# Sixteen of forty embedding fields picked on chip by key and part, and the slot loop reordered by class

## The chip, the cores and the metric

One Trainium2 chip, eight NeuronCores, one program on all of them with each core on its own 256 of the 2048 rows of the batch. The metric is the device time of the slowest core in microseconds (us); a profiled execution also gives the span from the first to the last instruction of each core.

## The reference

Forty embedding fields per row (tables of 1000, 1250, 12500 or 125000 rows of 32 floats), a bilinear product for each of the 780 pairs of fields, and three dense layers.

```python
e = jnp.stack([tbl_0[ids[:, 0]], ..., tbl_39[ids[:, 39]]], axis=1)   # 2048 x 40 x 32
z = jnp.einsum('bke,kef,bkf->bk', e[:, I], W, e[:, J])              # all pairs I < J, W 780 x 32 x 32
h = jnp.concatenate([z, dense_ctx], axis=1)                          # 780 + 16
h = jnp.maximum(h @ W_top1 + b_top1, 0.0)                            # 796 -> 512
h = jnp.maximum(h @ W_top2 + b_top2, 0.0)                            # 512 -> 256
y = h @ W_top3                                                       # 256 -> 1
```

## The kernel before

A core's 256 rows are two tiles of 128. The fields are in groups of eight. Four groups (32 fields) are **gathered** from the tables in memory by GpSimd, one indirect DMA of 128 rows for each field and tile (L421, 64 in all): a round is the eight of one group and tile, and `pool.wait_ge(gathered[q - 1], 16 * GROUP)` (L417) holds a round back until all rows of the one before have landed. The fifth group, eight **hot** fields with tables of 1000 rows, is picked on chip: 32 comparisons on VectorE of the ids with row numbers (`hot_compare`, L763) give one-hot matrices, with which TensorE multiplies the tables (`hot_sources`, L468).

A number is carried as a high and a low half (fp32r), split by ScalarE (`split_high`, L627) and VectorE (`split_low`, L755). TensorE transposes the split rows (`sources`, L441), ScalarE copies them out, and DMAs on ScalarE's queue (L641, L642) duplicate them to the other half of the partitions, which gives the **sources** `et`. ScalarE also copies the rows as they are into `vt`, the fields that are **met** (`met_fields`, L650).

The 780 pairs stand in 25 **slots** of 1024 columns, in seven classes of four slots (one class has a single small slot). The loop runs over n, 25 slots of tile 0 and then 25 of tile 1. At slot n TensorE multiplies four sources with their weights into one of two PSUM buffers (`a_of`, L510), and VectorE multiplies that with the met fields into one of two product buffers `prod` (`multiply`, L806). When a class is complete, its products are summed over the 32 embedding columns by transposes that accumulate in PSUM (`sums_of`, L531), one per column. For some classes GpSimd (`add_slots`, L411) and VectorE (`add_parts`, L815) first add the upper half of the columns to the lower, so that 16 or 8 transposes do. ScalarE copies the sums (`copy_sums`, L673), and `top1`, `top2`, `top3` with `relu1`, `relu2` are the dense layers, for each tile when its classes are done. Where the pieces of a class stand in each engine's order is written out by hand (`HI_AT`, `T_AT`, `TOP1_AT` and the like).

The weights (24 slots of 128 partitions x 4 KB) are read in three chunks and split; SyncE's queue then copies the halves to all four quarters of the partitions with DMAs of 256 KB (`copies_of`, L345: 8, 16 and 16), and TensorE spreads the first four slots itself (`spread_weights`, L453).

Of the kernel before, what the change touches and what calls it, by code (L numbers as in the profile page):

```python
# [19 lines left out]
TILES = ROWS // P  # L20

HOT = (6, 23, 26, 30, 32, 34, 35, 39)
ORDER = [f for f in range(FIELDS) if f not in HOT] + list(HOT)
GROUP = 8
GATHERED = FIELDS - len(HOT)
GROUPS = GATHERED // GROUP
HOT_GROUP = GROUPS
RING = 2 * GROUP  # L30
ETS = 3


VOCAB, PARTS = 1000, 8
PAIRS = len(HOT) // 2

HALF_ROWS = [slice(len(HOT) * PARTS // 2 * i, len(HOT) * PARTS // 2 * (i + 1)) for i in range(2)]
HOT_RING = 3

V_AT = [0, GROUP, RING + GROUP, RING + 2 * GROUP]
V_HOT = [2 * (RING + GROUP), 2 * (RING + GROUP) + GROUP + 4]
V_ROW = V_HOT[-1] + GROUP + 4


# [4 lines left out]
SLOT_OF = ([(CROSS, HOT_GROUP, met, 0) for met in range(2)] + [(OWN, 0, a) for a in range(4)]  # L51
           + [(CROSS, HOT_GROUP, met, 0) for met in range(2, 4)]
           + [(CROSS, HOT_GROUP, met, 1) for met in range(4)]
           + [(CROSS, 2, met, a) for met in range(2) for a in range(2)]
           + [(CROSS, 3, met, a) for met in range(2) for a in range(2)]
           + [(OWN_S, HOT_GROUP, 0)]
           + [(OWN, 2, a) for a in range(4)])
SLOTS = len(SLOT_OF)
CLASSES = 7


SMALL = CLASSES - 2
SMALL_AT = 4 * SMALL
CLASS_OF = [(s + 3 * (s > SMALL_AT)) // 4 for s in range(SLOTS)]
CLASS_FIRST = [CLASS_OF.index(k) for k in range(CLASSES)]
CLASS_END = [SLOTS - 1 - CLASS_OF[::-1].index(k) for k in range(CLASSES)]
FULL = [k for k in range(CLASSES) if k != SMALL]
END = TILES * SLOTS


HALVED = {(0, 2), (0, 4), (0, 6)} | {(1, k) for k in FULL}
QUARTERED = {(1, k) for k in FULL[:-1]}

POOL_HALVED = [(0, 6)] + [(1, k) for k in FULL]
POOL_ADDS = [SLOTS * t + CLASS_FIRST[k] + i for t, k in POOL_HALVED for i in (1, 3)][:-1]

# [15 lines left out]
def column_of(s):  # L92

    return sum(len(met) for i in range(CLASS_FIRST[CLASS_OF[s]], s) for _, _, met in MET[i])
# [4 lines left out]
CLASS_ROWS = [112 if k == SMALL else sum(len(met) for s in range(SLOTS) if CLASS_OF[s] == k for _, _, met in MET[s])  # L99
              for k in range(CLASSES)]  # L100
assert sum(len(met) for x in MET for _, _, met in x) == FIELDS * (FIELDS - 1) // 2


PLACE = [SLOTS - 1 if s == SMALL_AT else s - (s > SMALL_AT) for s in range(SLOTS)]
W_AT = [SLOT * place for place in PLACE]
S_WIDTH = 28 * EMB
S_AT = W_AT[SMALL_AT]
W_ALL = S_AT + S_WIDTH
CHUNKS = 3
CHUNK = 2 * SLOT  # L110
# [12 lines left out]
HOT_V_PIECES = [range(2 * i, 2 * i + 2) for i in range(TILES * PAIRS)]
SMALL_LOW_AT = 2
CHUNK_C_AT = 6
CHUNK_C_LOW_AT = 9
TOP1_AT = [[26, 27, 30, 32, 33, 35, 36], [38, 40, 44, 46, 50, 53, 53]]
RELU1_AT = [40, 52]
TOP2_AT = [42, 53]
RELU2_AT = [43, 53]  # L130
TOP3_AT = [44, 54]
Y_AT = [45, 54]
QUARTER_AT = 3
LAST = 55


def class_at(n):
    return divmod(n, SLOTS)[0], CLASS_OF[n % SLOTS]


def addition(n):

    t, s = divmod(n, SLOTS)
    return t, CLASS_OF[s], slice(column_of(s - 1), column_of(s) + 4 * len(MET[s][0][2])), EMB // 2


def vector_adds(n):

    out = []
    before = n - 1  # L150
    if 0 <= before < END:
        t, k = class_at(before)
        if (t, k) in HALVED and before not in POOL_ADDS and (before - SLOTS * t - CLASS_FIRST[k]) % 2:
            out.append(addition(before))
    for t, k in sorted(QUARTERED):
        if n == SLOTS * t + CLASS_END[k] + QUARTER_AT:
            out.append((t, k, slice(0, CLASS_ROWS[k]), EMB // 4))
    return out


def vector_adds_until(t, k):

    adds = [x[:2] for n in range(LAST) for x in vector_adds(n)]
    return len(adds) - adds[::-1].index((t, k)) if (t, k) in adds else 0


def pool_adds_until(t, k):
    adds = [class_at(n) for n in POOL_ADDS]
    return len(adds) - adds[::-1].index((t, k)) if (t, k) in adds else 0


def parts_of(t, k):

    return 8 if k == SMALL else EMB // 4 if (t, k) in QUARTERED else EMB // 2 if (t, k) in HALVED else EMB


def sums_at(n):

    out = []
    for t in range(TILES):  # L180
        for k in range(CLASSES):
            count = parts_of(t, k)

            if k == SMALL:
                pieces, first = 1, 4 if t else 5
            elif (t, k) in QUARTERED:
                pieces, first = 1, 5
            elif (t, k) in HALVED:
                pieces, first = (1, 2) if t else (1, 4) if (t, k) in POOL_HALVED else (2, 3)
            else:  # L190
                pieces, first = 3, 2
            i = n - (SLOTS * t + CLASS_END[k] + first)
            if 0 <= i < pieces:
                out.append((t, k, range(count * i // pieces, count * (i + 1) // pieces), count))
    return out


def last_source(q):

    t, g = divmod(q, GROUPS)  # L200
    return SLOTS * t + max(s for s in range(SLOTS) if any(j // GROUP == g for j, _, _ in MET[s]))


def last_met(t, g):
    return SLOTS * t + max(s for s in range(SLOTS) if any(i // GROUP == g for _, _, met in MET[s] for i in met))


def first_uses(s):

    groups = [{j // GROUP for j, _, _ in x} for x in MET]  # L210
    meets = [{i // GROUP for _, _, met in x for i in met} for x in MET]
    return groups[s] - set().union(*groups[:s]), meets[s] - set().union(*meets[:s])


def build(nc, ids, ids_hot, tables, hot_tables, w, w_s, dense, w1, b1, w2, b2, w3, ident, rows, out):
    with ExitStack() as ctx:
        def sb(name, shape, dt=F32):
            return ctx.enter_context(nc.sbuf_tensor(name, shape, dt))

        def psum(name, shape):  # L220
            return ctx.enter_context(nc.psum_tensor(name, shape, F32))

        def sem(name):
            return ctx.enter_context(nc.semaphore(name))


        w_sb = sb("w_sb", [P, W_ALL])
# [86 lines left out]
        def layer1(t):  # L314

            return (h_ps, t_ps)[t]
# [90 lines left out]
        def _(pool):  # L407
# [17 lines left out]
            for n in POOL_ADDS:  # L425
                add_slots(n)
# [504 lines left out]
```

## Time and profile before

| | us |
|---|---|
| median of three runs | 181.92 |
| lowest and highest | 180.08, 186.48 |
| profiled execution | 181.15 |
| its span, slowest core (5) | 178.9 |
| its span, quickest core (1) | 170.9 |
| VectorE, TensorE, GpSimd busy, core 5 | 101.3, 107.8, 96.3 |

The page is that of the slowest core. Engines: PE is TensorE's matmuls, PEld its weight loads, DVE is VectorE, ACT ScalarE, POOL GpSimd, SP SyncE; a q behind a name is the engine's own instruction queue, as for DMAs that it issues. PEclk is the granted clock as a share of 2.4 GHz. "issue" is idle time for which the profile shows no wait, "remote" and "another core or an unknown queue" a wait whose end it can't place. A row in time begins with its start and its length; in brackets stand the idle time before it and what ended that.

### The profile page before, as it was taken

How to read it: one execution, taken by the hardware profiler on the slowest of the kernel's cores; microseconds unless marked ns; L12 is line 12 of the kernel's file. 1: busy time of each engine (PE TensorE's matmuls, PEld its weight loads, DVE VectorE, ACT ScalarE, POOL GpSimd, SP SyncE). 2: the span in 40 equal slices, each digit the busy share in tenths (PEclk: the TensorE clock that was granted, in tenths of full speed). 3: DMA queues.
4: the chain of work that ended last, by engine and by line, in shares of the span. 5: the costliest groups of instructions: out<-in, count | busy, mean ns of one | idle time of the engine just before them, and what ended most of it. 6: DMA issues, size and time to landing. Idle time of an engine off the chain costs nothing.

```text
span 178.9 us, 1920 instructions; the slowest of 8 cores (170.9 to 178.9 us)
## 1 busy us (share of the span) xinstructions
PE 107.8 (60%) x704; PEld 93.5 (52%) x704; DVE 101.3 (57%) x115; ACT 44.3 (25%) x86; POOL 96.3 (54%) x81
## 2 busy tenths in 40 slices
PE   0029912118198910707352379988988879698884
PEld 0026601107176900707331279976987868687783
DVE  1258851018379602012600298599989999989900
ACT  2246085025034014210000120502525202010122
POOL 2781068417806757757578088201877559465600
PEclk9999985555569995555555556999999999999999
DMA  6899999999996502100298978693100220000000
GB/s 137 258 315 244 209 231 211 230 224 222 212 188 204 143 11 57 29 11 11 44 215 209 241 168 186 188 356 80 34 0 0 62 60 0 4 0 0 0 0 4
DMA packets 11021, 22.36 MB, mean 125 GB/s; under 512 B 2946, under 2 KB 8228, under 8 KB 9220
## 3 DMA queue, kind: packets, MB, share of 16 engines
q1 hardware_dynamic: 4004, 18.49, 40.8%
q10 hardware_dynamic: 4960, 2.69, 6.9%
q0 software_dynamic: 2048, 1.05, 3.9%
q8 instruction: 6, 0.10, 0.2%
q14 instruction: 3, 0.02, 0.0%
HBM read 8.89 MB, written 0.00 MB: 50 GB/s over the span
## 4 chain that ended last, share of the span: by engine, by line
POOL 20%; DVE 19%; another core or an unknown queue 17%; DMA 15%; PE 14%; issue 11%; ACT 2%; DVEq 0%; ACTq 0%
POOL raw L421 16%; DMA raw<-tbl_d,ids_sb 14%; DVE prod L806 14%; PE a_ps L510 4%; POOL prod L411 4%; PE z_ps L531 4%; DVE prod L815 2%; PE o_ps L531 2%; PE h_ps L563 2%; PE t_ps L549 2%; DMA ids_sb<-ids_d 1%; DVE top_w L745 1%; DVE hl L755 1%; DVE prod_s L795 1%
## 5 line engine op out<-in xcount | busy, mean ns | idle before, releaser
L421 POOL DMA_INDIRECT raw<-tbl_d,ids_sb x64 | 64.8, 1013 | 48.1 <-DMA raw<-tbl_d,ids_sb 29.8
L806 DVE TENSOR_TENSOR prod<-a_ps,vt 128x1024 f32<-128x1024 f32 (+1 forms) x48 | 56.0, 1194 | 37.5 <-remote 34.5
L411 POOL TENSOR_TENSOR prod<-prod 128x1024 f32<-128x1024 f32 (+1 forms) x13 | 31.3, 2414 | 23.9 <-DVE prod L806 23.7
L510 PE MATMUL a_ps<-w_sb,et 128*128 128x256 f32 (+1 forms) x128 | 25.1, 326 | 8.1 <-issue 4.7
L510 PE MATMUL a_ps<-w_sb,et_hot 128*128 128x256 f32 (+2 forms) x80 | 16.7, 335 | 18.0 <-issue 13.3
L510 PEld LDWEIGHTS a_ps<-w_sb,et 128*128 128x128 f32 x128 | 19.4, 215 | 11.2 <-issue 5.4
L531 PE MATMUL o_ps<-id_sb,prod 128*128 128x128 f32 (+1 forms) x104 | 17.6, 317 | 11.1 <-issue 11.1
L510 PEld LDWEIGHTS a_ps<-w_sb,et_hot 128*128 128x128 f32 x80 | 12.7, 223 | 18.7 <-issue 18.3
L531 PEld LDWEIGHTS o_ps<-id_sb,prod 128*128 128x128 f32 (+1 forms) x104 | 14.1, 160 | 13.8 <-issue 13.8
L763 DVE TENSOR_SCALAR hot<-prod,rows_sb 128x512 fp32r<-128x512 int32 x32 | 13.8, 488 | 5.6 <-issue 4.6
L815 DVE TENSOR_TENSOR prod<-prod 128x1024 f32<-128x1024 f32 (+2 forms) x10 | 16.2, 1618 | 0.0
L441 PE MATMUL t_ps<-id_sb,hl 128*128 128x128 f32 x32 | 6.3, 333 | 14.8 <-DVE hl L755 10.3
L531 PE MATMUL z_ps<-id_sb,prod 128*128 128x128 f32 (+1 forms) x96 | 13.1, 286 | 1.8 <-issue 1.4
L453 PE MATMUL a_ps<-w_sb,et 128*128 128x512 f32 x16 | 5.4, 466 | 12.1 <-issue 12.1
L441 PEld LDWEIGHTS t_ps<-id_sb,hl 128*128 128x128 f32 x32 | 4.4, 169 | 15.7 <-DVE hl L755 15.7
L755 DVE TENSOR_TENSOR hl<-raw,hl 128x256 fp32r<-128x256 f32 x8 | 4.7, 582 | 13.7 <-ACT hl L627 11.3
L531 PEld LDWEIGHTS z_ps<-id_sb,prod 128*128 128x128 f32 (+1 forms) x96 | 11.2, 147 | 2.3 <-issue 1.6
L637 ACT ACTIVATE et<-t_ps 64x512 fp32r<-64x512 f32 x8 | 4.7, 585 | 29.2 <-remote 24.6
L453 PEld LDWEIGHTS a_ps<-w_sb,et 128*128 128x128 f32 x16 | 3.4, 236 | 12.6 <-issue 12.1
L650 ACT ACTIVATE vt<-raw 128x256 f32<-128x256 f32 x8 | 5.2, 653 | 13.7 <-DMA raw<-tbl_d,ids_sb 9.7
L673 ACT ACTIVATE zt<-z_ps 128x128 f32<-128x128 f32 (+2 forms) x7 | 1.9, 278 | 25.2 <-PE z_ps L531 19.5
L549 PE MATMUL h_ps<-zt,top_w 128*128 128x128 f32 (+1 forms) x56 | 7.4, 275 | 0.0
(50 smaller groups left out, 113.5 us busy)
## 6 DMA issues: line engine op xcount, KB each, us to landing
w_sb<-top_w SPq DMA_DIRECT2D x32, 256.0 KB
top_w<-w_d SPq DMA_DIRECT2D x2, 1024.0 KB, 18.9
w_sb<-w_sb SPq DMA_DIRECT2D x8, 256.0 KB, 9.4
et<-et ACTq DMA_DIRECT2D x16, 128.0 KB
top_w<-w_top_d SPq DMA_DIRECT2D x1, 1792.0 KB, 8.0
prod<-hot_tables_d SPq DMA_DIRECT2D x2, 512.0 KB, 5.1
prod<-w_d SPq DMA_DIRECT2D x1, 1024.0 KB, 8.0
prod<-ids_hot_d SPq DMA_DIRECT2D x2, 512.0 KB
```

The lines of the kernel that those rows point to most:

```text
L411: nc.gpsimd.tensor_tensor(*operands(addition(n)), ALU.add).then_inc(pool_added, 1)
L421: pool.indirect_dma_start(out=raw[:, q, i, :], out_offset=None, in_=tables[f], in_offset=bass.IndirectOffsetOnAxis(ap=ids_sb[:, t, f:f + 1 ...
L441: last = nc.tensor.transpose(t_ps[:, u, :], pair, id_sb[:])
L453: last = mm(a_ps[:, s % 2, 512 * half:512 * half + 512], to_rows.bitcast(F32R), of[:, at:at + 512].bitcast(F32R), start=i == 0, stop=i == 1)
L510: last = mm(a_ps[:, n % 2, column:column + width], of.bitcast(F32R), w_sb[:, at:at + width].bitcast(F32R), start=True, stop=True, skip_gro ...
L531: last = mm(sums(c, size), of[:, e, 0:size], id_sb[:], is_transpose=True, start=e == 0, stop=e == count - 1, skip_group_check=True)
L549: last = mm(layer1(t)[:, o, :], w1_sb[0:size, k, P * o:P * o + P], zt[0:size, k, :], start=k == 0 and o == 0, stop=k == CLASSES - 1, skip_ ...
L650: last = copy(vt[:, :, V_AT[g]:V_AT[g] + GROUP], of, ACT.Copy)
L755: tt(hl[:, :, 1, :].bitcast(F32R), raw[:, q], hl[:, :, 0, :], ALU.subtract).then_inc(l_split, 1)
L763: nc.vector.tensor_scalar(hot[:, unit % HOT_RING].bitcast(F32R), hot_ids[:, 2 * p:2 * p + 2], rows_sb[:, k:k + 1], None, ALU.is_equal).the ...
L806: tt(to.rearrange("p e (j i) -> p j e i", j=4), of, met, ALU.mult).then_inc(a_free, 1)
L815: tt(*operands(add), ALU.add).then_inc(vector_added, 1)
```

## The change

- Sixteen fields are hot now, in two groups: the eight of before with tables of 1000 rows in 8 parts, and eight with tables of 1250 rows in 10 parts. An id is a key (0 to 124) times the parts plus a part. VectorE computes keys and part masks (`keys`, `masks`); TensorE broadcasts the keys to all partitions (`spread_keys`), VectorE compares them with 0 to 127 (`compare`, 8 of two fields each), TensorE multiplies the one-hot keys with all parts of a table at once (`pick_rows`), VectorE masks (`mask_rows`), and transposes sum the parts (`sum_quad`). The result is split, put into `vt` (`hot_values`, `hot_met`) and, by matmuls, into the sources of all partitions (`hot_places`, `copy_hot`).
- Three groups are gathered: 48 indirect DMAs in six rounds, the two tiles of a group one after the other, each round in two halves, into a ring of three places. The wait for all rows of the round before stands ahead of each round. GpSimd also takes the low halves of the second group's tables, of four weight chunks and of the small slot.
- The loop runs over 14 units, a class and a tile each, so that both tiles of a class follow one another. The first units need hot groups alone. All sums go through one PSUM buffer; halving is in two additions a unit (11 on GpSimd, 5 on VectorE), no quarters.
- The splits are written twice side by side, so that the transposes give all partitions at once and the duplicating DMAs go.
- The weights come in six chunks, one per class; SyncE's queue copies each with 16 DMAs of 128 KB (96 in all), and TensorE spreads none.
- The top layers of tile 0 stand next to those of tile 1.

The core of the diff (of 621 lines taken out and 763 put in):

```diff
-HOT = (6, 23, 26, 30, 32, 34, 35, 39)
+HOT = ((6, 23, 26, 30, 32, 34, 35, 39), (0, 1, 3, 4, 8, 10, 14, 20))
+SLOT_OF = ([(OWN, 0, a) for a in range(4)]
+           + [(CROSS, g, 2, a) for g in (0, 1) for a in range(2)]
+           + [(CROSS, g, 3, a) for g in (0, 1) for a in range(2)]
+           + [(OWN, 2, a) for a in range(4)]
+           + [(CROSS, g, 4, a) for g in (0, 1) for a in range(2)]
+           + [(CROSS, g, 4, a) for g in (2, 3) for a in range(2)]
+           + [(OWN_S, 4, 0)])
+UNITS = [(0, 0), (0, 1), (1, 0), (1, 1), (2, 0), (2, 1), (3, 0), (3, 1), (4, 0), (5, 0), (4, 1), (5, 1),
+         (SMALL, 0), (SMALL, 1)]
+POOL_ADDS = [(4, 0), (5, 0), (6, 0), (7, 0), (8, 0), (8, 1), (9, 0), (9, 1), (10, 0), (10, 1), (11, 0)]
+VECTOR_ADDS = [(4, 1), (5, 1), (6, 1), (7, 1), (11, 1)]
...
 SyncE
+            sp.wait_ge(table_low_done[0], 2)
+            chunk(2)
+            chunk(3)
+            sp.wait_ge(w_low, 1)
+            copies_of(0)
             sp.wait_ge(w_low, 2)
+            copies_of(1)
+            ...
+            sp.dma_start(b1_sb[:], b1).then_inc(bias_in, 16)
...
 GpSimd
+                if q >= RAWS and not half:
+                    pool.wait_ge(l_split, q - RAWS + 1)
+                    pool.wait_ge(v_ready[2 + (q - RAWS) // TILES], (q - RAWS) % TILES + 1)
+                if q and not half:
                     pool.wait_ge(gathered[q - 1], 16 * GROUP)
...
+            gathers(0, 0)
+            gathers(0, 1)
+            table_low_of(0)
+            table_low_of(1)
+            gathers(1, 0)
+            gathers(1, 1)
+            ...
+            weights_low(2)
+            gathers(2, 0)
+            weights_low(3)
+            gathers(2, 1)
+            gathers(3, 0)
+            weights_low(4)
+            gathers(3, 1)
+            gathers(4, 0)
+            add(*POOL_ADDS[0])
+            gathers(4, 1)
+            weights_low(5)
+            add(*POOL_ADDS[1])
+            gathers(5, 0)
+            add(*POOL_ADDS[2])
+            gathers(5, 1)
+            for x in POOL_ADDS[3:]:
+                add(*x)
...
 TensorE, ahead of the loop
+            for i in range(GROUP):
+                spread_keys(i)
+            for x in range(4):
+                pick_rows(x)
+            sum_quad(0)
+            pick_rows(4)
+            pick_rows(5)
+            sum_quad(1)
+            pick_rows(6)
+            ...
+            pick_rows(9)
+            hot_values(0)
+            hot_places(0)
+            pick_rows(10)
+            pick_rows(11)
+            sum_quad(2)
+            sum_quad(3)
+            hot_places(1)
+            hot_values(1)
+            hot_places(2)
+            hot_places(3)
...
 ScalarE, ahead of the loop
+            copy_hot(3)
+            act.wait_ge(bias_in, 48)
...
 VectorE, ahead of the loop
+            keys()
+            masks()
+            for i in range(4):
+                compare(i)
             table_low_of(0)
+            weights_low(0)
+            for i in range(4, GROUP):
+                compare(i)
+            table_low_of(1)
+            for x in range(4):
+                mask_rows(x)
+            weights_low(1)
```

## Rows read from the trace of the kernel before

**Rows 1.** Spans and granted clocks of all cores.

```profile
core 1: 170.9 us, clock 0.870
...
core 5: 178.9 us, clock 0.800
```

**Rows 2.** The chain that ended last by line, cores 5 and 1.

```profile
by line: another core or an unknown queue 17.1%; POOL raw L421 16.2%; DMA raw<-tbl_d,ids_sb 13.9%; DVE prod L806 13.7%; issue 10.8%; PE a_ps L510 4.2%; POOL prod L411 4.0%; PE z_ps L531 3.5%; DVE prod L815 2.4%; PE o_ps L531 2.3%; PE h_ps L
...
by line: POOL raw L421 33.9%; DMA raw<-tbl_d,ids_sb 23.0%; issue 14.5%; POOL prod L411 6.7%; DVE prod L806 5.7%; PE z_ps L531 3.1%; PE o_ps L531 2.4%; PE h_ps L563 2.2%; PE t_ps L549 1.6%; PE a_ps L510 1.4%; DMA ids_sb<-ids_d 1.3%; DVE prod
```

**Rows 3.** GpSimd on core 1 in time: start, length, idle before.

```profile
3.23 1.09 POOL L421 DMA_INDIRECT raw<-tbl_d,ids_sb  x1 [2.78 <-DMA ids_sb<-ids_d]
...
23.42 0.99 POOL L421 DMA_INDIRECT raw<-tbl_d,ids_sb  x1 [9.46 <-DMA raw<-tbl_d,ids_sb]
...
60.60 0.94 POOL L421 DMA_INDIRECT raw<-tbl_d,ids_sb  x1 [0.27 <-issue]
...
65.93 0.94 POOL L421 DMA_INDIRECT raw<-tbl_d,ids_sb  x1 [1.96 <-DMA raw<-tbl_d,ids_sb]
...
107.99 0.94 POOL L421 DMA_INDIRECT raw<-tbl_d,ids_sb  x1 [3.86 <-DMA raw<-tbl_d,ids_sb]
```

**Rows 4.** Waits of core 5, longest first: total, times, longest.

```profile
DVE prod L806 <- remote: 34.5, 5, 13.8
```

**Rows 5.** Core 5 in time, VectorE's first and last of the stretch.

```profile
120.11 1.15 DVE L795 TENSOR_TENSOR prod_s<-a_ps,vt 128x512 f32<-128x512 f32 x2
...
166.26 2.08 DVE L806 TENSOR_TENSOR prod<-a_ps,vt 128x896 f32<-128x896 f32 x2
```

**Rows 6.** Core 5 windows: busy PE, PEld, DVE, ACT, POOL; PEclk, DMA, GB/s.

```profile
20.00:40.00 20.00, 5.15 (x23) 2.98 (x22) 5.54 (x11) 7.03 (x11) 9.05 (x9) 0.63 1.00 219
...
103.00:110.00 7.00, 6.10 (x27) 5.94 (x28) 7.00 (x8) 0.86 (x3) 5.65 (x6) 0.50 0.88 188
...
120.00:168.40 48.40, 41.15 (x327) 37.46 (x327) 46.73 (x42) 11.73 (x29) 31.08 (x13) 1.00 0.12 27
```

**Rows 7.** DMA issues of core 5 in time.

```profile
1.20 0.46 ACTq L694 DMA_DIRECT2D rows_sb<-rows_d  x1
...
27.04 21.15 SPq L345 DMA_DIRECT2D w_sb<-top_w  x16
...
45.47 1.46 ACTq L642 DMA_DIRECT2D et<-et  x1
...
69.26 0.62 ACTq L641 DMA_DIRECT2D et<-et  x1
```

**Rows 8.** DMA issues of core 5: KB each, us to landing.

```profile
rows_sb<-rows_d ACTq DMA_DIRECT2D x1, 4.0 KB, 5.4
b_sb<-b_top_d SPq DMA_DIRECT2D x1, 2.0 KB, 8.1
```

**Rows 9.** Groups by shape, core 5: busy us, mean ns.

```profile
L806 DVE TENSOR_TENSOR prod<-a_ps,vt 128x1024 f32<-128x1024 f32 x40 | 47.7, 1216 | 36.7 <-remote 34.5 <-issue 1.3 <-PE a_ps L510 0.6
L411 POOL TENSOR_TENSOR prod<-prod 128x1024 f32<-128x1024 f32 x11 | 27.1, 2470 | 23.5 <-DVE prod L806 23.3
...
L763 DVE TENSOR_SCALAR hot<-prod,rows_sb 128x512 fp32r<-128x512 int32 x32 | 13.8, 488 | 5.6 <-issue 4.6 <-PE o_ps L468 1.0
...
L815 DVE TENSOR_TENSOR prod<-prod 128x1024 f32<-128x1024 f32 x8 | 12.6, 1573 | 0.0
...
L823 DVE TENSOR_TENSOR pick_sb<-id_sb 128x32 fp32r<-128x32 f32 x1 | 0.2, 181 | 0.0
```

**Rows 10.** TensorE's weight loads on core 5 in time.

```profile
72.38 2.08 PEld L531 LDWEIGHTS o_ps<-id_sb,prod 128*120 128x120 f32 x10
...
103.09 0.93 PEld L510 LDWEIGHTS a_ps<-w_sb,et 128*128 128x128 f32 x4 [0.69 <-DVE prod L806]
...
131.17 1.77 PEld L531 LDWEIGHTS z_ps<-id_sb,prod 128*120 128x120 f32 x16
...
156.94 1.02 PEld L510 LDWEIGHTS a_ps<-w_sb,et 128*128 128x128 f32 x8
```

More of the change, by code:

```diff
@@ L58 @@
 SLOTS = len(SLOT_OF)
 CLASSES = 7
[L62 to L75, printed above, removed]
+SMALL = 6
@@ L177, in sums_at @@
+WEIGHTS_AT = {4: 4, 17: 5}
+TOP1_AT = [28, 29, 30, 31, 32, 33, 35, 37, 41, 45, 49, 51, 51, 52]
+RELU1_AT = [51, 52]
+TOP2_AT = [52, 53]
+TOP3_AT = [53, 54]
+LAST = 55
 def sums_at(n):
     out = []
[L180 to L194, printed above, removed]
@@ L195, in sums_at @@
-    return out
[L198 to L212, printed above, removed]
@@ L215, in build @@
-def build(nc, ids, ids_hot, tables, hot_tables, w, w_s, dense, w1, b1, w2, b2, w3, ident, rows, out):
+    for u, (k, t) in enumerate(UNITS):
+        if k == SMALL:
+            count, pieces, first = 8, 1, 1 + (1 - t)
+        elif u in HALVED:
+            count, pieces, first = EMB // 2, 1, 4 if (u, 1) in POOL_ADDS else 3
+        else:
+            count, pieces, first = EMB, 3, 2
+        i = n - (UNIT_END[u] + first)
+        if 0 <= i < pieces:
+            out.append((u, range(count * i // pieces, count * (i + 1) // pieces), count))
@@ L305, in build @@
         z_read = sem("z_read")
+        top1_done = [sem(f"top1_done{t}") for t in range(TILES)]
         dense_in = sem("dense_in")
@@ new lines, in sum_quad @@
+            def sum_quad(d):
+                g = d // 2
+                pe.wait_ge(masked, (2, 4, 8, 12)[d])
+                if d == 2:
+                    pe.wait_ge(hot_low, 1)
+                of = quads[d % 2][:, 0:4 * TILES * PARTS[g] * EMB].rearrange(
+                    "p (t s x) -> p t s x", t=TILES, x=P)
+                for t in range(TILES):
+                    at = ROWS * (d % 2) + P * t
+                    for s in range(PARTS[g]):
+                        last = mm(h_ps[:, at:at + P], of[:, t, s, :], id_sb[:], is_transpose=True,
+                                  start=s == 0, stop=s == PARTS[g] - 1, skip_group_check=True)
+                last.then_inc(quad_summed, 1)
@@ new lines, in hot_places @@
+            def hot_places(d):
+                r = A_PS_ORDER.index(("places", d))
+                if d == 0:
+                    pe.wait_ge(places_ready, 1)
+                a_ps_left(r)
+                pe.wait_ge(hot_low, d // 2 + 1)
+                for i in range(4):
+                    for part, of in enumerate((high_hot, low_hot)):
+                        last = mm(a_ps[:, r % 2, ROWS * i:ROWS * i + ROWS],
+                                  places[:, i, part:part + 4, :].rearrange("p r c -> p (r c)").bitcast(F32R),
+                                  of[:, ROWS * (d % 2):ROWS * (d % 2) + ROWS].bitcast(F32R),
+                                  start=part == 0, stop=part == 1, skip_group_check=True)
+                last.then_inc(hot_placed, 1)
@@ L485, in a_of, with sources @@
+            def sources(q, half):
+                pe.wait_ge(l_split, q + 1)
+                if q or half:
+                    pe.wait_ge(e_copied, 2 * q + half)
+                for u in range(4):
+                    of = hl[:, 4 * half + u].rearrange("p a s e -> p (a s e)")
+                    last = nc.tensor.transpose(t_ps[:, u, :], of, id_sb[:])
+                last.then_inc(e_transposed, 1)
             def a_of(n):
-                t, s = divmod(n, SLOTS)
+                u, k, t, i = STREAM[n]
+                s = 4 * k + i
@@ L703, in _ @@
+            split_hot(1)
             copy_hot(1)
[L704 to L735 removed]
```

1001 lines of the change are left out of this document (525 added, 476 removed).

## The prediction

> **What bounds the kernel now.** I read the spans of all cores first [rows 1]: 170.9 to 178.9 us, so a cause that one core shows alone explains 8 us at most. Then the chain that ended last, on the slowest core and on the quickest [rows 2]. On core 1 over half of it is the gather line and the landing of its rows; with the issue gaps it is 71%. Its GpSimd rows say how [rows 3]: a group of eight gathers starts when the rows of the group before have landed, and the eighth starts at 107.99: (107.99 - 3.23) / 7 = 15.0 us a round. Issuing eight takes 9.7 us (0.94 plus 0.27 each); the rest is landing, 9.46 us beside the first loads, 1.96 to 3.86 in the rounds from the fifth on. On core 5 VectorE stood 34.5 us for something that the profile can't name [rows 4], much of it while the other cores wait for rows.
>
> Behind the last gathers comes the second bound. From 120.11 us, where VectorE starts slot 20, to 168.34, where it ends slot 49, thirty slots take 48.2 us, 1.61 us each [rows 5]. There VectorE is busy 46.73 of 48.4 us and TensorE 41.15, at a granted clock of 1.00 [rows 6]. That is the slot loop's pace once rows and weights are there. 10.6 us of tail follow to the end of the span.
>
> **The gathers.** 64 become 48, six rounds in place of eight: 2 x 15.0 = 30.0 us off that queue. More counts: the first eight slots need hot fields alone, the third group of fields is first met at slot 8, the fourth at 16, the fifth at 32. At 15.0 us a round from 3.2 us the third group's two tiles are in at 33, the fourth's at 63. The wait for all of a group's rows is there before and after. So the gathers no longer decide when the loop starts; the on-chip pick does, and I sum from there.
>
> **Start of the loop, S.** The pick is a chain through VectorE and TensorE.
> - Constants: the row-number load is issued at 1.20 [rows 7] and takes 5.4 us [rows 8]; its successor is in at 6.6.
> - Keys and masks: 13 small VectorE operations, eight of them waited for before the next. Unseen here; between 0.18 us (32 wide) and 0.49 (512 wide) [rows 9], 2.3 to 6.4 us; most are 16 to 32 wide, and the waits add, so 4. Now 10.6.
> - Eight compares of 512 elements, out of PSUM now: 0.49 from SBUF, half of a 1024-wide product from PSUM 0.61 [rows 9]; at 0.6, 4.8. Two subtractions 1024 wide stand between them, taken at the product's 1.22: first pick at 17.9. A third subtraction ends at 19.1.
> - Four masked products of 1.22: 24.0. TensorE, one ahead, ends pick 3 near 23.
> - From there it is TensorE's: 32 pick matmuls (eight of four), 32 placing matmuls, 72 part-summing and 16 value transposes. At clock 1.00 a transpose goes at 1.77 / 16 = 0.11 and a 256-wide matmul at 1.02 / 8 = 0.13, taken as 0.14 since the picks are 320 wide; at 0.50 they take 2.08 / 10 = 0.21 and 0.93 / 4 = 0.23 [rows 10]. So 88 x 0.11 + 64 x 0.14 = 18.6 us, or 88 x 0.21 + 64 x 0.235 = 33.5. Three handovers to ScalarE and VectorE and back, with copies of 0.6 to 1.0, stand in TensorE's order: about 5, an estimate from those widths.
> - S is 23 + 18.6 + 5 = 46.6 to 23 + 33.5 + 5 = 61.5.
>
> A second chain ends at nearly the same place. SyncE loads 3.4 MB, waits for the subtraction that ends at 19.1, loads 1.0 MB and issues 32 copies of 128 KB, 4.2 MB. At 219 GB/s [rows 6] these 5.2 MB take 24 us: 43. The bias loads are queued behind them, such a load took 8.1 us to land [rows 8], and ScalarE enters the loop only when they are in: 52 with the issues before them. I take S = 52, inside the pick's bounds and at the end of this chain.
>
> **The loop.** 50 slots still. VectorE: 48 products of 1.2, the small two of 1.2, five halving additions of 1.57 [rows 9], six splits 512 wide of 0.65 (between the compare's 0.49 and the product's 1.22): 72 us. TensorE: 208 matmuls of 0.13, 272 summing and 48 splitting transposes of 0.11, twelve first-layer groups of eight at 0.13: 75. Neither can go below 75, and they alternate on two PSUM buffers, so the measured pace decides: 50 x 1.61 = 80.5 us; bounds 75 and 88 (a tenth over). GpSimd has eleven additions of 2.47 [rows 9] and, new, two table subtractions (1280 wide, 3.1), four weight subtractions of 2.47 and a small one. The first ones lie in the landing waits of the first two rounds and cost nothing; without that cover each moves every later round by its length. The later ones stand between half rounds, and an addition of 2.47 ahead of the fifth round's second half is itself queued behind the product of slot 17; that round's rows are due only at slot 32. ScalarE trades 16 half-high copies and 16 DMA issues on its queue for 12 full copies.
>
> **The tail.** Both tiles now go through the top layers at the end. To the 10.6 us come a second layer 2 (16 matmuls, 2.1), its relus, and a result DMA for which the second result waits: about 5.4, so 16, bounds 12 and 18.
>
> **The sum.** 52 + 80.5 + 16 = 148.5 us. The start was laid out from unhindered rows and the time is the slowest core's, so half of the 8 us of [rows 1] is added: 152.5. The profiled execution took 181.15 us for a span of 178.9; 2.25 lie outside: 154.8. The median of the runs shown, 181.92, is 0.8 above it: 155.6, forecast 156 us, 14% less. Ends: 46.6 + 75 + 12 + 0 + 3 = 137, and 61.5 + 88 + 18 + 4 + 3 = 175.
>
> **Rivals.** Half clock through the pick. For it: core 5 was granted 0.50, the lower level of 1.2 GHz, from 103 to 110 us although TensorE was busy 6.10 of 7 us there, and 0.63 from 20 to 40 us [rows 6]; the pick follows 10 us of thin work. Against it: as busy a TensorE held 1.00 for 48 us [rows 6]. S = 62, time 166 us. The Trainium skill (TensorE: Matmul & The Clock Gate, section on the clock gate) states that the lower clock is the default and activity lifts it; the trace agrees with both, and leaves open how soon.
>
> The gather queue still decides. Its order is tied to the loop: the fourth round waits for the first one's split (its buffer has three places), at S + 4.5; then come six half rounds of 4.9, two subtractions, two additions and three landings. With 4 us each the last rows are in at S + 56; with the 9.46 of [rows 3] at S + 73, and the ten slots that follow, 16 us, end at S + 89 against S + 80.5: 164 us. For it: copies fill the DMA engines until about 100 us. Against it: landings of 1.96 to 3.86 later on [rows 3].
>
> The other side: the weight copies become the bound. 40 copies of 256 KB become 96 of 128 KB, as TensorE spreads none any more. Sixteen of 256 KB took 21.15 us in a full queue, 1.32 each; 128 KB on ScalarE's queue took 0.62, and 1.46 when crowded [rows 7]. If a copy costs by its count, 1.32 us, a class takes 21 us, and with 30 us before and between them the sixth is in at 30 + 96 x 1.32 = 157; its slots, from 36 on, then take 14 x 1.61 + 16 = 38.5: span 195, 197 us, slower. At 0.65 it is in at 92, ahead of slot 36 at S + 58 = 110. It begins to decide at 0.83 us a copy, and turns the change slower at 1.16. 256 KB in 1.32 us is 198 GB/s, near what the engines move anyway [rows 6], so I take it for a price of bytes. The Trainium skill (DMA: Bandwidth & Descriptors, section on the anatomy of one DMA) has about 2.0 us fixed per DMA, and in its bandwidth section advises transfers of 1 MiB. Paid in a row that is an estimate of 96 x 2.3 = 221 us by that page; the 0.62 us rows show such costs overlapping, and the measurement decides.
>
> That the change doesn't do what it says, with rows still awaited before slot 0, would leave about 180; slot 0 needs no gathered row.
>
> **How the numbers follow.** Forecast, 148 to 163 us: 0.56. Half clock, 166: 0.16. Gather queue, 164: 0.11. A start as quick as its rows, 141: 0.09. Copies by count, 197: 0.04. Two of the slow cases at once, near 180: 0.04. Two in a hundred of the time, 3.6 us, are about what a measurement can tell. Faster 0.92, same 0.04, slower 0.04. The range 141 to 173 takes in the two slow cases of one cause and leaves out the rest.
>
> **What would show it.** After: no chain through gathers; first product at 48 to 56 us; 1.5 to 1.75 us a slot; 9 to 11 us for the copies of a class; a tail near 16. Wrong if TensorE is granted 0.50 between 25 and 50 us, if a copy takes over 0.83 us, if VectorE waits for rows after slot 32, or if unnamed stalls like those of [rows 4] fall into the pick, where no other wait hides them.

## The result, and the profile after

The changed kernel takes 160.49 us (median of ten runs, 158.54 to 162.05), the kernel before beside it 180.29 us: a ratio of 0.887, 95% interval 0.882 to 0.892. The forecast was 156 us, range 141 to 173. The profiled execution took 159.93 us for a span of 158.1, so 1.8 us lie outside.

The spans and clocks of all cores, which answer [rows 1]:

```profile
core 0: 148.9 us, clock 0.977
core 1: 147.3 us, clock 0.964
core 2: 149.4 us, clock 0.965
core 3: 146.9 us, clock 0.965
core 4: 154.6 us, clock 0.956
core 5: 158.1 us, clock 0.935
core 6: 157.2 us, clock 0.967
core 7: 154.4 us, clock 0.978
die 0 (median of its cores): 148.1 us, clock 0.965
die 1 (median of its cores): 155.9 us, clock 0.962
```

The quickest core lost 24 us, the slowest 21. The two dies differ by 8 us; in all 12 executions that were recorded die 1 is the longer (156.1 against 147.7 us as means of four cores). One die is longer by such an amount in most executions of this program, and which one changes with the chip; so below a variant is judged by the cores of its undisturbed die where its median hangs on the other.

The chain that ended last by line, cores 1 and 5, against [rows 2]:

```profile
by line: POOL raw L397 21.8%; DMA raw<-tbl_d,ids_sb 11.2%; issue 10.0%; PE z_ps L594 9.3%; DMA top_w<-hot_tables_d 8.0%; PE a_ps L571 6.2%; POOL top_w L409 4.9%; POOL w_sb L404 4.6%; PE h_ps L614 4.2%; POOL prod L413 3.9%; PE o_ps L614 3.1%
...
by line: PE z_ps L594 15.9%; PE a_ps L571 10.8%; issue 10.2%; another core or an unknown queue 10.1%; DVE prod L950 6.5%; POOL raw L397 5.6%; POOL prod L413 4.5%; PE h_ps L614 3.5%; PE t_ps L550 2.9%; PE o_ps L614 2.9%; DMA top_w<-w_d 2.3%;
```

On core 1 the chain as the profile draws it still runs through GpSimd from 16.7 to 97 us, but gathers, landing and issue hold 43% of it, where they held 71%. On core 5 the gathers are a side matter, and 10.1% is a wait that the profile can't name.

VectorE's first product, slot 20 and last small product, cores 1 and 5 (start, length, idle before); they answer [rows 5]:

```profile
46.55 3.35 DVE L950 TENSOR_TENSOR prod<-a_ps,vt 128x1024 f32<-128x1024 f32 x3 [4.00 <-PE a_ps L571]
...
78.75 1.22 DVE L950 TENSOR_TENSOR prod<-a_ps,vt 128x1024 f32<-128x1024 f32 x1 [3.15 <-ACT vt L721]
...
133.86 1.18 DVE L939 TENSOR_TENSOR prod<-a_ps,vt 128x512 f32<-128x512 f32 x2 [2.13 <-issue]
```

```profile
58.14 3.35 DVE L950 TENSOR_TENSOR prod<-a_ps,vt 128x1024 f32<-128x1024 f32 x3 [6.31 <-PE a_ps L571]
...
144.65 1.18 DVE L939 TENSOR_TENSOR prod<-a_ps,vt 128x512 f32<-128x512 f32 x2 [2.13 <-issue]
```

So core 1 is 46.55 of start, 88.5 of loop (to 135.04) and 12.3 of tail; core 5 is 58.14, 87.7 and 12.3. Between these two the loops agree and the start differs; over all cores the first products start at 45.5 to 46.8 us on die 0 and 54.8 to 58.1 on die 1, and the loops take 88.5 to 90.9 and 87.2 to 87.7 us.

Where core 5 lost it: ScalarE and VectorE in time, then two windows.

```profile
34.85 0.60 ACT L732 ACTIVATE w_sb<-h_ps 128x512 fp32r<-128x512 f32 x1 [9.16 <-remote]
...
41.46 1.03 ACT L737 ACTIVATE et<-a_ps 128x1024 fp32r<-128x1024 f32 x1 [5.07 <-issue]
...
50.51 0.60 ACT L732 ACTIVATE w_sb<-h_ps 128x512 fp32r<-128x512 f32 x1 [6.92 <-remote]
```

```profile
34.91 1.55 DVE L902 TENSOR_TENSOR prod<-a_ps,prod 128x640 f32<-128x640 f32 x2 [6.87 <-remote]
```

```profile
36.00:40.00 4.00, 4.00 (x17) 3.96 (x18) 2.71 (x4) 0.39 (x1) 3.31 (x4) 0.50 1.02 235
52.00:56.00 4.00, 4.00 (x20) 4.00 (x20) 0.00 (x0) 1.08 (x4) 0.00 (x0) 0.50 1.03 214
```

Those that ended near 34.9 waited for sums and picks that TensorE had ended by 29.2 us, and went on within 0.06 us of each other. Core 1 has the same copies at 28.96 (idle 0.83) and 41.23. These are stalls of the kind of [rows 4], now in the pick; all four cores of die 1 have them, no core of die 0. Behind them TensorE was granted 0.50, its lower level of 1.2 GHz, where the cores of die 0 have 1.00 from 32 to 48 us. The matmuls that core 1 did in 3.2 us (from 30.51, and again from 42.60) took core 5 5.4 and 5.2 (from 35.88 and 51.89). So of the 11.6 us by which core 5 starts its loop later, an estimate of 4 is the clock and the rest the stalls.

Windows of core 1 (busy PE, PEld, DVE, ACT, POOL; granted clock, DMA share, GB/s), the loop's two first stretches and its last, for [rows 6]:

```profile
46.50:78.70 32.20, 28.04 (x237) 26.76 (x236) 24.88 (x23) 10.51 (x21) 19.29 (x18) 1.00 0.81 197
78.70:98.00 19.30, 14.23 (x92) 13.17 (x92) 16.44 (x14) 3.15 (x8) 17.17 (x13) 0.82 0.87 222
98.00:135.10 37.10, 34.10 (x276) 32.76 (x276) 27.52 (x27) 5.88 (x14) 23.03 (x12) 0.95 0.18 54
```

Twenty slots in 32.2 us, 1.61 each, of which the last 3.15 are the wait of slot 20 shown above; nine in 19.3, 2.14 each, with TensorE busy three quarters; twenty-one in 37.1, 1.77 each, with TensorE busy 92%.

The sixteen copies of the last class on SyncE of core 1, against [rows 7]:

```profile
88.05 10.15 SPq L318 DMA_DIRECT2D w_sb<-top_w  x16
```

They were issued 0.63 us apart, 128 KB each.

### The profile page after: what moved, and what is told of

The parts are those of the page before. It is cut to its first block, busy times and chain, and to the rows that moved or that the text cites. A ratio compares the mean times of both kernels' runs of the same rounds, so it can differ in the third digit from the quotient of the medians.

```text
span 158.1 us, 2268 instructions; the slowest of 8 cores (146.9 to 158.1 us)
## 1 busy us (share of the span) xinstructions
PE 120.7 (76%) x880; PEld 112.3 (71%) x880; DVE 96.9 (61%) x104; ACT 42.5 (27%) x80; POOL 94.0 (59%) x70
## 4 chain that ended last, share of the span: by engine, by line
PE 45%; DVE 12%; POOL 11%; issue 10%; another core or an unknown queue 10%; ACT 5%; DMA 4%; SPq 1%; DVEq 0%; ACTq 0%
PE z_ps L594 16%; PE a_ps L571 11%; DVE prod L950 7%; POOL raw L397 6%; POOL prod L413 5%; PE h_ps L614 4%; PE t_ps L550 3%; PE o_ps L614 3%; DMA top_w<-w_d 2%; PE a_ps L536 2%; DMA prod<-ids_row_d 2%; DVE w_sb L876 2%; PE z_ps L458 2%; DVE et L872 1%
## 5 line engine op out<-in xcount | busy, mean ns | idle before, releaser
L397 POOL DMA_INDIRECT raw<-tbl_d,ids_sb x48 | 49.0, 1021 | 30.5 <-DVE hl L911 13.2
L571 PE MATMUL a_ps<-w_sb,et 128*128 128x256 f32 (+3 forms) x208 | 36.7, 306 | 4.5 <-DVE prod L950 3.3
L594 PE MATMUL z_ps<-id_sb,prod 128*128 128x128 f32 (+2 forms) x272 | 35.1, 281 | 5.2 <-issue 4.2
L594 PEld LDWEIGHTS z_ps<-id_sb,prod 128*128 128x128 f32 (+2 forms) x272 | 31.4, 143 | 6.2 <-issue 5.6
L571 PEld LDWEIGHTS a_ps<-w_sb,et 128*128 128x128 f32 x208 | 28.5, 197 | 7.1 <-DVE prod L950 5.2
L413 POOL TENSOR_TENSOR prod<-prod 128x1024 f32<-128x1024 f32 x11 | 26.5, 2416 | 10.8 <-DVE prod L950 10.6
L902 DVE TENSOR_TENSOR prod<-a_ps,prod 128x640 f32<-128x640 f32 (+1 forms) x12 | 11.2, 953 | 11.3 <-remote 6.9
L495 PEld LDWEIGHTS a_ps<-w_sb,et 128*128 128x128 f32 x32 | 7.6, 238 | 9.7 <-issue 9.6
L954 DVE TENSOR_TENSOR prod<-prod 128x1024 f32<-128x1024 f32 (+1 forms) x5 | 8.4, 1687 | 0.0
L511 PE MATMUL h_ps<-id_sb,prod 128*128 128x128 f32 x72 | 8.3, 272 | 0.0
L511 PEld LDWEIGHTS h_ps<-id_sb,prod 128*128 128x128 f32 x72 | 8.0, 141 | 0.0
L497 PEld LDWEIGHTS a_ps<-w_sb,et 128*128 128x128 f32 x32 | 7.7, 241 | 0.0
```

Source lines behind the costliest of these rows:

```text
L397: pool.indirect_dma_start(out=raw[:, q % RAWS, i, :], out_offset=None, in_=tables[f], in_offset=bass.IndirectOffsetOnAxis(ap=ids_sb[:, t, ...
L413: nc.gpsimd.tensor_tensor(*operands(u, h), ALU.add).then_inc(pool_added, 1)
L495: mm(to, keys, high.bitcast(F32R), start=True, stop=False, skip_group_check=True)
L497: last = mm(to, keys, low.bitcast(F32R), start=False, stop=True, skip_group_check=True)
L511: last = mm(h_ps[:, at:at + P], of[:, t, s, :], id_sb[:], is_transpose=True, start=s == 0, stop=s == PARTS[g] - 1, skip_group_check=True)
L571: last = mm(a_ps[:, n % 2, column:column + width], of.bitcast(F32R), w_sb[:, at:at + width].bitcast(F32R), start=True, stop=True, skip_gro ...
```

## The experiments

Theory A: the gather rounds bound the kernel before. Theory B: in the changed kernel GpSimd's queue sets what the quick cores still take. Theory C: the unnamed stalls come from DMA queues full of weight copies. Theory D, formed after the third run: they happen while row gathers are in flight. Theory E: TensorE's matmuls set the loop.

**Two rounds of the kernel before cut short.**

```diff
-                    pool.wait_ge(gathered[q - 1], 16 * GROUP)
+                    pool.wait_ge(gathered[q - 1], 32 if q - 1 in (6, 7) else 16 * GROUP)
+                if q in (6, 7):
+                    pool.dma_start(raw[:, q, 1:, :], w[0, :, 0:224]...).then_inc(gathered[q], 16)
-                for i in range(GROUP):
+                for i in range(1 if q in (6, 7) else GROUP):
```

> The kernel before, with its last two gather rounds cut from eight row gathers to one and an ordinary load (the seven other fields of those rounds are not looked up, their places hold other numbers). Theory A, the rounds bound the kernel before: each cut round loses seven issues of 1.21 us, 8.5 us, and a part of its landing, so the last round ends 14 to 20 us earlier and the time falls from 180 to 160 to 166 us. Rival, the slot loop or the weight copies would have come next at once: the time falls by less than 5 us, to 175 or more.

178.7 us, beside 182.73 for the kernel before. By the median the rival wins; the cores say otherwise. In the profiled execution seven of eight ended at 160.3 to 163.5 us, where the cores of the kernel before on this chip have a median of 173.9, and the eighth alone is late:

```profile
core 2: 162.7 us, clock 0.874
core 3: 177.3 us, clock 0.856
core 4: 161.3 us, clock 0.873
```

Core 3 stood in unnamed waits of 6 to 9 us between 66 and 90 us. On core 1 the last round started at 104.0, where [rows 3] has 107.99 and seven more issues behind it, and the chain still ran through gathers (28.5% issue, 20.7% landing). In the other three executions cores 1 and 3 are late, up to 184.8 us, and the other six end at 158.6 to 165.8. So theory A holds on six cores or seven, at 11 us, below the 14 to 20 expected; the metric, the slowest core, hid it.

**No wait for the round before.**

```diff
-                if q and not half:
-                    pool.wait_ge(gathered[q - 1], 16 * GROUP)
```

> The changed kernel without GpSimd's wait for the rows of the round before; the ring of three buffers still holds it back. Theory B, GpSimd's queue with its landing waits sets the pace behind slot 20: on the cores that have such waits (10.6 us on core 1) the last product moves 5 to 8 us forward, the spans of cores 0 to 3 go from 147-149 to 140-143 us; cores 4 to 7, whose rounds waited little, gain 0 to 3 us, so the time is 156 to 160 us. Rival, the pace of the loop is that of VectorE and TensorE themselves: no core gains over 2 us. Rival, the wait kept the transfers apart: without it landings grow and the time is 160 to 164 us.

166.65 us. The undisturbed die (here die 1) ended at 146.1 us as a mean of four cores, 1.6 less than the 147.7 above, not 5 to 8. Theory B keeps the sign at most, and by this mean the first rival, no gain over 2 us, is what came: the one kernel that ran twice on two chips (146.7 and 146.1, below) differs by 0.6 in it. The other die got longer, 162.6 as a mean; in the trace two half rounds ran together without the wait, 69.6 to 79.0 us on core 1, and VectorE stood 6.5 us there in an unnamed wait.

**The copies of two classes behind the pick.**

```diff
+            sp.wait_ge(hot_placed, 4)
             sp.wait_ge(w_low, 1)
             copies_of(0)
```

> The changed kernel with the weight copies of the first two classes held back until the pick has ended. Theory C, the unnamed stalls in the pick on cores 4 to 7 come from the full DMA queues: they vanish, the pick ends on all cores at 42 to 46 us, the first product waits 15 us for its copies and starts near 60 on all cores, spans agree within 3 us and the time is 163 to 169 us. Rival, the stalls belong to those cores whatever the queues hold: the pick ends there at 54 to 58 us, their first product starts near 70, and the time is 174 us or more.

181.58 us, the rival's number, but for another reason in part: the first products (63.9 to 67.7 us on the late die) came before the 70 that it named, and the loops took 97 to 103 us on all cores. On core 4, of the quick die, TensorE stood 12.21 us ahead of slot 0 for the copies, and 11.46 us later, as ScalarE waited for the bias loads queued behind them until 73.03. So the time settles nothing between the two; the stalls do. Core 1, in a stretch in which the DMA engines were 9% busy:

```profile
24.00:32.00 8.00, 4.12 (x33) 3.85 (x31) 3.44 (x6) 1.54 (x2) 6.59 (x7) 1.00 0.09 15
```

```profile
29.08 0.60 ACT L733 ACTIVATE w_sb<-h_ps 128x512 fp32r<-128x512 f32 x1 [5.17 <-remote]
...
31.29 0.82 DVE L903 TENSOR_TENSOR prod<-a_ps,prod 128x640 f32<-128x640 f32 x1 [4.55 <-remote]
```

The stalls are there without the copies, shorter than the 9.16 and 6.87 of core 5 above, on all cores of one die, and this time it is die 0. Theory C falls. What ran in that stretch was GpSimd's second round, 21.4 to 31.6 us.

**Table subtractions on VectorE.**

```diff
             gathers(0, 1)
-            table_low_of(0)
-            table_low_of(1)
             gathers(1, 0)
...
                 mask_rows(x)
+                if x in (0, 2):
+                    table_low_of(2 + x // 2)
```

> The changed kernel with the two table subtractions of GpSimd (6.8 us in its queue) done by VectorE between the first masks. Theory B: GpSimd's second round starts 7 us sooner and everything behind it in that queue; cores 0 to 3 lose 3 to 6 us of span, to 142-145 us; VectorE's second subtraction, 3.1 us beside GpSimd's, falls to 1.2 to 1.5, its two new ones cost about 1.5 each. The slowest cores gain 0 to 3 us: 157 to 161 us. Rival, the pick through VectorE sets the start on every core: first products start 1 to 3 us later, and the time is 161 to 164 us.

154.01 us. VectorE's second subtraction fell as expected:

```profile
17.36 1.22 DVE L874 TENSOR_TENSOR w_sb<-top_w,w_sb 128x1024 fp32r<-128x1024 f32 x1
20.82 1.48 DVE L874 TENSOR_TENSOR w_sb<-top_w,w_sb 128x1280 fp32r<-128x1280 f32 x1
24.48 1.48 DVE L874 TENSOR_TENSOR w_sb<-top_w,w_sb 128x1280 fp32r<-128x1280 f32 x1
```

In the changed kernel the first of these took 3.18 us on core 1, beside GpSimd's 6.77. The gain came from elsewhere than theory B had it: the undisturbed die gained 1.0 us (146.7), the disturbed one 5.4 (150.7 against 156.1), since its first products moved from 55-58 to 48-51 us. On core 1 the second round is now issued from 18.9 to 31.5 us, ahead of the places in the pick that had stalled until 35. ScalarE's first copy of the pick still falls into that batch, at 29.79 us, and was not late (3.48 us idle, 3.39 on core 7 of the quick die): a batch doesn't always bring a stall. What is left is waits of up to 7.08 us beside the third round.

**The second round behind the pick.**

```diff
-            gathers(1, 0)
-            gathers(1, 1)
             pool.wait_ge(w_s_high, 1)
...
             weights_low(2)
-            gathers(2, 0)
             weights_low(3)
+            pool.wait_ge(hot_placed, 4)
+            gathers(1, 0)
+            gathers(1, 1)
+            gathers(2, 0)
             gathers(2, 1)
```

> The changed kernel with GpSimd's second round of gathers, and all behind it, held back until the pick has ended; its weight subtractions go ahead of them. Theory D, the unnamed stalls happen only while row gathers are in flight: no unnamed wait of VectorE or ScalarE is left between 20 us and the first product, which starts at 43 to 48 us on all eight cores (in the changed kernel 46 on one die, 55 to 58 on the other). The rows of the later groups come some 15 to 20 us later, so slots from 12 on wait for them, and the time is 156 to 166 us. Rival, the stalls belong to these instructions on a disturbed die whatever GpSimd does: first products stay at 54 to 58 us on one die and the time is 167 to 174 us.

168.25 us. First products start at 45.6 to 47.9 us on all eight cores, with the copies in place: the DMA engines of core 5 were 100% busy from 20 to 30 us and VectorE 9.20 of 10.

```profile
20.00:30.00 10.00, 8.84 (x65) 8.22 (x64) 9.20 (x10) 3.73 (x5) 6.66 (x4) 1.00 1.00 246
```

No unnamed wait is left in the pick. They came back in the loop, with the gathers; core 5's VectorE, and GpSimd's first and last issue of the second and third round:

```profile
57.34 1.23 DVE L951 TENSOR_TENSOR prod<-a_ps,vt 128x1024 f32<-128x1024 f32 x1 [5.29 <-remote]
71.42 2.22 DVE L951 TENSOR_TENSOR prod<-a_ps,vt 128x896 f32<-128x896 f32 x2 [6.81 <-remote]
```

```profile
45.30 0.95 POOL L397 DMA_INDIRECT raw<-tbl_d,ids_sb  x1 [14.01 <-PE a_ps L537]
53.81 0.94 POOL L397 DMA_INDIRECT raw<-tbl_d,ids_sb  x1 [0.27 <-issue]
59.43 0.94 POOL L397 DMA_INDIRECT raw<-tbl_d,ids_sb  x1 [4.67 <-DMA raw<-tbl_d,ids_sb]
68.13 0.95 POOL L397 DMA_INDIRECT raw<-tbl_d,ids_sb  x1 [0.27 <-issue]
```

With the run that held the copies back this is the cross: copies away and gathers there, stalls; copies there and gathers away, none. The time is 2 us above what was expected and in the rival's range, but the rival's sign, first products at 54 to 58 us on one die, did not come: the loops took 104 to 107 us, up to 19 more, as they waited for the later rows.

**GpSimd's and ScalarE's orders**, on the kernel with the tables on VectorE.

```diff
-WEIGHTS_AT = {4: 4, 17: 5}
+WEIGHTS_AT = {4: 4, 18: 5}
...
             gathers(4, 1)
+            add(*POOL_ADDS[1])
             weights_low(5)
-            add(*POOL_ADDS[1])
-            gathers(5, 0)
             add(*POOL_ADDS[2])
+            gathers(5, 0)
+            add(*POOL_ADDS[3])
             gathers(5, 1)
```

> The kernel with the table subtractions on VectorE, in which also GpSimd makes each halving addition ahead of the weight subtraction or the half round that stood before it, and ScalarE copies the rows met by slot 20 before it waits for the buffer of the last weights. Theory B, what GpSimd's and ScalarE's orders make late sets the pace behind slot 20: the last thirty slots take 50 to 53 us in place of 54 to 60, and the time is 149 to 152 us. Rival, the thirty slots are bound by TensorE and VectorE: no core gains over 1 us there and the time stays at 153 to 155 us.

158.41 us, beyond both ranges. On its undisturbed cores 0 to 3 the last thirty slots, from the start of slot 20, took 55.0 to 61.5 us; the quick cores of two traces of the kernel without the new orders have 55.6 to 61.1 and 56.2 to 57.4. So the orders gained nothing there, as the rival says; the late die (152.6 us as a mean, where that kernel has 150.7) makes the time.

**The second round in two halves**, on the kernel above.

```diff
             gathers(1, 0)
-            gathers(1, 1)
             pool.wait_ge(w_s_high, 1)
...
             weights_low(2)
-            gathers(2, 0)
+            gathers(1, 1)
             weights_low(3)
+            gathers(2, 0)
             gathers(2, 1)
```

> The kernel with the corrected orders, in which the second round of gathers is also issued in two halves with GpSimd's subtractions between them. Theory D: an unnamed stall lasts until the rows in flight have landed, so the ones in the pick become shorter, no core's first product is later than 50 us, and the time is 147 to 151 us. Rival, the length of a batch doesn't matter: first products as in the kernel with the corrected orders and the same time within 1 us; the rows of the second round come 5 us later, which costs nothing before slot 12 or up to 3 us if they are late.

165.75 us: a miss. The stalls at 18 to 36 us are gone, but the edit joined the halves of the third round into one batch, and the stall in that batch became the longest of all; core 5's ScalarE, and GpSimd's first and last issue of the batch:

```profile
54.34 0.60 ACT L731 ACTIVATE w_sb<-h_ps 128x512 fp32r<-128x512 f32 x1 [12.15 <-remote]
```

```profile
42.05 0.96 POOL L397 DMA_INDIRECT raw<-tbl_d,ids_sb  x1 [3.23 <-DMA raw<-tbl_d,ids_sb]
...
50.56 0.94 POOL L397 DMA_INDIRECT raw<-tbl_d,ids_sb  x1 [0.27 <-issue]
```

It begins with the batch and ends 2.8 us behind its last issue. The quick die lost too: its first products start at 51.2 to 51.9 us, not 45.9 to 47.4. There GpSimd's subtractions had moved beside VectorE's work, and on core 1 a subtraction of VectorE took 3.08 us and a cast 2.50, 1.22 and 0.35 in the changed kernel.

**Units 4 and 5 summed whole.**

```diff
-POOL_ADDS = [(4, 0), (5, 0), (6, 0), ...
+POOL_ADDS = [(6, 0), ...
-VECTOR_ADDS = [(4, 1), (5, 1), (6, 1), ...
+VECTOR_ADDS = [(6, 1), ...
```

> The changed kernel in which units 4 and 5 are no longer halved ahead of their sums: TensorE sums 32 blocks a unit in place of 16, 32 transposes of 0.11 us more, 3.5 us; VectorE loses two additions, 3 to 4 us; GpSimd loses two of 2.4 us that stood between its half rounds. Theory E, TensorE's matmuls set the loop's pace: the loops of all cores grow by 2 to 4 us, the time is 162 to 165 us. Theory B, GpSimd's queue sets it: they shrink by 2 to 5 us, the time is 155 to 159 us.

163.28 us, inside theory E's range, but by the undisturbed die 146.0, 1.7 less: 3.5 us more of TensorE did not lengthen the loops there (88.3 us as a mean, 89.7 in the changed kernel). The edit also takes two additions each from GpSimd and VectorE, and what each was worth isn't told apart. On the other die the loops took 3 us longer; in the trace the two halves of the fifth round, without the addition between them, are one batch, 73.5 to 83.1 us on core 1, and ScalarE stood 10.77 us in an unnamed wait there.

**Four more additions on VectorE.**

```diff
-VECTOR_ADDS = [(4, 1), ...
+VECTOR_ADDS = [(2, 0), (2, 1), (3, 0), (3, 1), (4, 1), ...
```

> The changed kernel in which VectorE also halves units 2 and 3, with four additions of 1.5 us each, and TensorE sums 32 blocks less, 3.5 us. Theory E: the loops shrink by 1 to 3 us, the time is 157 to 160 us. Rival, VectorE sets the pace: they grow by 3 to 6 us, the time is 163 to 167 us.

163.53 us, inside the rival's range, but the undisturbed die has 148.4, 0.7 more, and its loops 89.5 us against 89.7: neither theory E's gain nor the rival's loss. Theory E falls as the one bound: neither more nor less summing on TensorE, paid for by VectorE, moves the loop by its length.

**The third round held**, on the kernel with the tables on VectorE, and that kernel once more beside it.

```diff
             weights_low(2)
+            pool.wait_ge(hot_low, 2)
             gathers(2, 0)
```

> The kernel with the table subtractions on VectorE, in which GpSimd's third round of gathers waits until ScalarE and VectorE have split the last values of the pick. Theory D: the unnamed stalls at 36 to 48 us go, first products start at 45 to 48 us on all cores, and the time is 149 to 153 us. Rival, the same stalls come back in the loop, where VectorE has no slack for them, or the later rows are now late: 154 to 159 us.

> The kernel with the table subtractions on VectorE once more, beside the one with the third round held back: the same time as in its first run within 1.5%, 152 to 156 us.

154.35 us and 153.8 us, the same, and the rival's number. In the pick cores 0, 1 and 3 had an unnamed wait of over 7 us without the hold; with it core 2 alone has them. But first products came at 48.4 to 49.8 us in place of 48.4 to 51.1, not at 45 to 48: the stall had moved with the batch. TensorE's slot 0 and VectorE's first product, cores 0 and 4 of the held kernel:

```profile
46.90 0.74 PE L570 MATMUL a_ps<-w_sb,et 128*128 128x256 f32 x4 [0.48 <-ACT et L736]
49.76 2.36 DVE L949 TENSOR_TENSOR prod<-a_ps,vt 128x1024 f32<-128x1024 f32 x2 [6.38 <-PE a_ps L570]
```

```profile
45.08 0.74 PE L570 MATMUL a_ps<-w_sb,et 128*128 128x256 f32 x4 [0.18 <-ACT et L736]
45.85 3.35 DVE L949 TENSOR_TENSOR prod<-a_ps,vt 128x1024 f32<-128x1024 f32 x3 [3.98 <-PE a_ps L570]
```

On all four cores of die 0 VectorE began 2.1 to 2.6 us behind the end of the matmuls it waited for, on die 1 0.03 to 0.04. The profile puts three of these waits down to TensorE, so the unnamed ones are not all.

On die 1 the last thirty slots went from 56.2-57.4 to 60.0-61.0 us. No row was late there: GpSimd's first halving addition, queued behind the gathers, came at 78.56 us in place of 74.91 (core 4), and TensorE stood 3.6 to 4.2 us for it on the four cores, where it had stood 0.4 to 1.3.

The kernel with the tables on VectorE is the best of all: 153.8 us, 0.864 of the kernel before on its chip (0.855 to 0.873), where the changed kernel has 0.887.

## Why the prediction was right, and where it was not

**The gathers.** Right for the rows: no core waits for them at the start of the loop, cores 1 and 5 not behind slot 32 either, and the cut rounds of the kernel before show the mechanism on six cores or seven. Two things were missed. On die 1 the batches of gathers still delay the start, by the stalls. And the two table subtractions, put at nothing, held the second round until 23.66 us on core 1, where it starts at 18.85 without them.

**Start of the loop.** The pick's chain was right at its quick end: 46.6 was the lower bound, 45.5 to 46.8 came out on die 0. Its parts missed and made up for each other: the constants were in at 5.2 on core 1 instead of 6.6; keys and masks took 3 us, not 4; a compare took 0.74, not 0.6; the third subtraction 3.18, not 1.22, beside GpSimd's. By the Trainium skill (SBUF — State Buffer, section on the two separate sides) VectorE's second read path is shared with GpSimd as an exclusive lock that a VectorE operation with two SBUF inputs needs, against a GpSimd operation that reads SBUF. The trace agrees: 3.18 us beside GpSimd's subtraction, 1.22 without. First pick 17.8 (forecast 17.9). Its matmuls went 0.21 us apart, the pace of the lower clock level, until 20.7 us, then 0.12; from there to the loop core 1 was granted 1.00. So the half-clock rival fell on die 0. On die 1 it came true in part, by a path that it did not name: behind the stalls core 5 was granted 0.50 from 36 to 40 and from 52 to 56 us, one of the signs of being wrong, and its S was 58.1, near the rival's 62.

The step that set S at 52 failed: "ScalarE enters the loop only when they are in". It did wait for the bias loads, 1.94 us until 48.62 on core 1, but slots 0 to 2 need nothing more of ScalarE. The second chain ended 3 us early and off the path.

**The loop.** The mis-sized term: 80.5 forecast, 88.5 measured on core 1, just above the bound of 88, and 87.2 to 90.9 on all cores. The pace of 1.61 was carried over from slots 20 to 49 of the kernel before. Core 1 kept it over the first twenty slots (32.2 us) by chance: their products took 29.1 us, and then slot 20 waited 3.15 for ScalarE, whose copy of met rows was queued behind the wait for the last weights' buffer (4.21 us). The next nine slots cost 4.8 us beyond the pace. Behind that wait TensorE was granted 0.50 from 78.7 to 82 us and 0.56 to 86, and a sum of 16 took 3.65 us, against 1.94. Later it stood 2.18 us ahead of a sum at 98.09. The chain links that sum to a GpSimd addition that ended at 97.04, but it also waits for VectorE's addition of the same unit, which ran beside GpSimd's and ended at 97.99; this one and a later one of its shape without GpSimd's:

```profile
94.84 3.15 DVE L954 TENSOR_TENSOR prod<-prod 128x896 f32<-128x896 f32 x1
...
105.55 1.08 DVE L954 TENSOR_TENSOR prod<-prod 128x896 f32<-128x896 f32 x1
```

The last twenty-one cost 3.3 more: by the window's counts TensorE had 368 matmuls in these thirty slots, 327 in the same slots of [rows 6], a likely reason that no run tests. Taking one wait away gives little: with the tables on VectorE three of the four quick cores did the first twenty slots in 29.5 us, and their loops still took 85.1 to 90.6. The experiments on single engines moved the span of the undisturbed die by under 2 us each (no round wait -1.6, two units whole -1.7, more halving +0.7, orders none), not far beyond the 0.6 by which one kernel differs between two chips. That three engines bind the loop in turn is argued from this, not shown, and what one change there would give stays open.

**The copies.** Right: 0.63 us each, half of the 1.32 for twice the bytes, so the rival by count fell. They landed 4.0 and 4.4 us after their issue (medians on core 1) but were issued 0.63 apart. By the Trainium skill (DMA: Bandwidth & Descriptors, anatomy of one DMA) about 2.0 us are fixed for a DMA on GpSimd's path; the copies go by SyncE, and whatever is fixed there overlapped.

**The tail.** 12.3, not 16, at the lower bound of 12: 1.7 us more than before where 5.4 were added up. The second layer 2 (2.00 us) is on the path; the rest of the addition was hidden.

**The slowest core.** "So half of the 8 us of [rows 1] is added": 4 forecast, 10.8 measured (158.1 against 147.3). This is the largest miss, and the one named beforehand: the stalls of [rows 4] fell into the pick. On the quick core the sum comes to 46.6 + 88.5 + 12.3 = 147.3, 1.2 below the 148.5 forecast, as the misses of S, loop and tail cancel; the 11.6 us by which core 5 starts later make the rest, and neither the stalls in the pick nor the lower clock behind them stood in the sum. So the forecast's nearness to the result owes something to errors of opposite sign.

**The rivals.** The gather queue as the bound of the loop was nearer than its price said: the chain of core 1 is drawn through it until 97 us, but taking its landing waits away gave 1.6 us, not the 8 in which the rival lay above the forecast.

## What to carry to other kernels

Read the spans of all cores before pricing a step, and put a wait that the profile can't name where it would fall after the change, not at half its old worth: on the late die here it cost all of its length, and the lower clock behind it came on top. A chain that goes through an engine is no price; take its wait out and see, and check what else the last link waits for. In two runs here batches of gathers that an edit had joined brought the longest stalls, though one trace each shows it; moving a batch ahead of the stretch that had stalled, by handing two subtractions to another engine, took the ratio to the kernel before from 0.887 to 0.864.

## What had not been expected of the hardware

In the 13 traces of this case there are 152 waits of VectorE and ScalarE that the profile puts down to another core or an unknown queue. Of these, 146 overlap a batch of GpSimd's row gathers and six begin up to 1.5 us behind one; all end at most 3.5 us behind the last issue of a batch, and in each trace all are on the cores of one die. That they depend on the gathers is shown by the cross of two runs, and by the held round, with which the stall moved; that a batch need not bring one, by the run with the tables on VectorE. How is open: in the changed kernel each stands on an instruction that waits for TensorE, and whether the signal or the waiting engine was late can't be read. A transfer of instructions, 16 KB, moves between 28 and 30 us on core 1 and on core 5 alike, so it doesn't tell them apart. Why one die has them and the other not wasn't settled either.
